# A decoder layer on one core: norm powers split, geometry and one relational block moved, banks and copies handed between VectorE and ScalarE

## The edit

`query_power` makes the inverse query norms in two instructions, heads 0 to 3 (8 columns) first, then the other 12 heads (24 columns), and `biases` waits for the part it needs; `biases` of the next sequence's pair 0 comes ahead of VectorE's last sum. `geometry` moves from the wait for the LayerNorm power to behind the evictions of relational 5, and the first eviction of relational 2 takes its place. Relational 6 is issued ahead of the first cross query projection, constant part last, and the second projection (`XQ[1]`) uses the bank of the values. The transposed null shares (`pn_t`) are copied by ScalarE, no longer by VectorE, and ScalarE's last sine comes after them. The step at which VectorE scales part 2 of the distances moves from 7 to 8. In the cross attention ScalarE copies both halves of every pair with an odd number, and VectorE none of them.

```diff
@@ -209,20 +209,20 @@
 
 
 
-        SPARE, TRANSPOSED = 4, (5, 6)
+        SPARE, TRANSPOSED, VALUES = 4, (5, 6), 7
         USES = ([("a", 5), ("a", 6)] + [("a", SPARE)] * 5
-                + [("v", 0), ("v", 1)] + [("v", 2)] + [("v", 5), ("v", 6)] + [("v", SPARE)]
+                + [("v", 0), ("v", 1)] + [("a", 2)] + [("v", 5), ("v", 6)] + [("v", SPARE)]
                 + [("v", 2), ("v", 3)] + [("v", 0), ("v", 1)] + [("v", 5), ("v", 6)]
-                + [("a", SPARE)] + [("v", 2), ("v", 3)] + [("a", SPARE)] + [("v", 0), ("v", 1)]
-                + [("a", SPARE)] + [("v", 5), ("v", 6)] + [("a", SPARE), ("a", 5)]
+                + [("a", SPARE)] + [("v", 2), ("v", 3)] + [("v", 0), ("v", 1)] + [("a", SPARE)]
+                + [("a", VALUES)] + [("v", 5), ("v", 6)] + [("a", SPARE), ("a", 5)]
                 + [("a", SPARE)] * 6 + [("a", 0), ("a", 1)]
                 + [("v", 1), ("v", 0)]
                 + [("v", SPARE)])
         RING, BANK = [who for who, _ in USES], [bank for _, bank in USES]
         XK, XV = (0, 1, 2, 3), (4, 6, 5, 30)
-        REL = (7, 10, 13, 15, 17, 20, 23, 26)
+        REL = (7, 10, 13, 15, 17, 20, 22, 26)
         PNT, OUT1, X1T = 9, 12, 19
-        XQ = (22, 25, 28, 29)
+        XQ = (24, 25, 28, 29)
         KV, XNT, KT, SS, SST, OUT2 = 31, 32, 37, 38, 39, 40
         QRY = (33, 34, 35, 36)
 
@@ -246,7 +246,13 @@
         def bank_of(u):
             if BANK[u] in TRANSPOSED:
                 return psT[:, TRANSPOSED.index(BANK[u]), :]
+            if BANK[u] == VALUES:
+                return psO[:, 0, :]
             return psS[:, BANK[u], :] if BANK[u] < SPARE else psO[:, 1, :]
+
+        def copied_by_vector(b, i):
+
+            return b * (CH + CH // 2) + (i + 1 if i < CH else CH + (i - CH) // 2 + 1)
 
         def place_of(c):
 
@@ -487,7 +493,7 @@
                         pe.wait_ge(s_ring_a, taken(b, XQ[3]))
                     if i >= 1:
                         pe.wait_ge(s_pta, b * NPAIR + i)
-                        pe.wait_ge(s_ptv, b * NPAIR + i)
+                        pe.wait_ge(s_ptv, copied_by_vector(b, i - 1))
                     for hh in range(2):
                         if first == 0:
                             places = ((0, 0, 0), (1, 0, P), (1, 1, 2 * P))
@@ -501,7 +507,7 @@
                 def values(p, first):
                     i = first + p
                     pe.wait_ge(s_pta, b * NPAIR + i + 1)
-                    pe.wait_ge(s_ptv, b * NPAIR + i + 1)
+                    pe.wait_ge(s_ptv, copied_by_vector(b, i))
                     if p >= 1:
                         pe.wait_ge(s_ot if first == 0 else s_ota, b * CH + p)
                     for j in range(NT):
@@ -578,7 +584,7 @@
                 first_out(6)
                 relational(1, True)
                 first_out(7)
-                pe.wait_ge(s_ring_v, taken(b, PNT))
+                pe.wait_ge(s_ring_a, taken(b, PNT))
                 for t in range(NT):
                     mm = nc.tensor.matmul(bank_of(OUT1)[:, t * D:(t + 1) * D], pn_t[:, t, :], vw[:, :], start=False,
                                           stop=(t == NT - 1))
@@ -595,11 +601,11 @@
                                                  x1[:, t, k * P:(k + 1) * P], ident[:, :])
                 mm.then_inc(s_ring, 1)
                 relational(5, True)
+                relational(6, False)
                 if b == 0:
                     pe.wait_ge(s_w2, 16 * LOADS_W2)
                 pe.wait_ge(s_ring_a, taken(b, X1T))
                 project(b, XQ[0], xwq, 0, xc_t)
-                relational(6, True)
                 project(b, XQ[1], xwq, 1, xc_t)
                 relational(7, True)
 
@@ -800,10 +806,10 @@
                 return bank_of(u)
 
 
-            LN1_POW, LN0_POW, KEY_POW, QUERY_POW, LN2_POW = 1, 2, 3, 4, 5
+            LN1_POW, LN0_POW, KEY_POW, QUERY_POW, LN2_POW = 1, 2, 3, 4, 6
 
             def powers(b, which):
-                return which - 1 if isinstance(b, int) and b < 0 else 3 + 5 * b + which
+                return which - 1 if isinstance(b, int) and b < 0 else 4 + 6 * b + which
 
 
             def geometry(b, then):
@@ -893,8 +899,8 @@
                      nc.vector.tensor_reduce(nmx[:, p, 2:4], two[:, :, n:n + NULLS + S], AX.X, ALU.max, negate=True))
 
             def biases(b, p):
-                if p == 0:
-                    dve.wait_ge(s_rstd, powers(b - 1, QUERY_POW))
+                if p < 2:
+                    dve.wait_ge(s_rstd, powers(b - 1, QUERY_POW) + p)
                 nc.vector.tensor_tensor(sbias[:, p, :].rearrange("p (t h) -> p t h", t=NT),
                                         nmx[:, p, :].rearrange("p (t h) -> p t h", t=NT),
                                         q_r[:, :, place_of(p):place_of(p) + 2], ALU.mult).then_inc(s_bias, 1)
@@ -930,16 +936,26 @@
                         nc.vector.tensor_copy(o_t[:, s - 3, :], psO[:, 0, 0:S]).then_inc(s_ot, 1)
                     if s == 1:
                         log_widths(b - 1, then)
-                    if s in (1, 4, 7):
-                        scaled(b - 1, s // 3, then)
-                    if s in (2, 5, 8):
-                        whole_turns(b - 1, s // 3, 0, then)
-                    if s in (3, 6, 8):
-                        whole_turns(b - 1, min(s // 3 - 1, 1) if s < 8 else 2, 1, then)
-                    if s == CH + 1:
+                    if s == 1:
+                        scaled(b - 1, 0, then)
+                    if s == 2:
+                        whole_turns(b - 1, 0, 0, then)
+                    if s == 3:
+                        whole_turns(b - 1, 0, 1, then)
+                    if s == 4:
+                        scaled(b - 1, 1, then)
+                    if s == 5:
+                        whole_turns(b - 1, 1, 0, then)
+                    if s == 6:
+                        whole_turns(b - 1, 1, 1, then)
+                    if s == 8:
+                        scaled(b - 1, 2, then)
+                        whole_turns(b - 1, 2, 0, then)
+                        whole_turns(b - 1, 2, 1, then)
+                    if s == 9:
                         scaled(b - 1, 3, then)
                         whole_turns(b - 1, 3, 0, then)
-                    if s == CH + 2:
+                    if s == 10:
                         whole_turns(b - 1, 3, 1, then)
                         if b >= 1:
                             dve.wait_ge(s_rstd, powers(b - 1, LN2_POW))
@@ -947,26 +963,23 @@
 
                 for half in range(2):
                     relational(0, half)
-                o = bank(b, PNT)
-                nc.vector.tensor_copy(pn_t[:, :, :].rearrange("p t s -> p (t s)"), o[0:H * NULLS, 0:S]).then_inc(s_ring_v, 1)
                 for half in range(2):
                     relational(1, half)
                 o = bank(b, OUT1)
+                if b >= 1:
+                    dve.wait_ge(s_seq, b + 1)
                 nc.vector.tensor_tensor(x1[:, :, :], x_in, o.rearrange("p (t d) -> p t d", t=NT), ALU.add).then_inc(s_ring_v, 1)
                 dve.wait_ge(s_ring_v, taken(b, OUT1))
                 statistics(x1, then)
-                if last:
-                    relational(2, 0)
-                else:
-                    geometry(b, then)
+                relational(2, 0)
                 dve.wait_ge(s_rstd, powers(b, LN1_POW))
                 normalise([x1[:, t, :] for t in range(NT)], x1).then_inc(s_x1, 1)
-                if not last:
-                    relational(2, 0)
                 relational(2, 1)
                 for n in (3, 4, 5):
                     for half in range(2):
                         relational(n, half)
+                    if not last and n == 5:
+                        geometry(b, then)
                 then(nc.vector.tensor_tensor(x1[:, :, :], x1[:, :, :], bo[:, :].unsqueeze(1).broadcast_to([P, NT, D]), ALU.add))
                 if not last:
                     token_statistics(b, then)
@@ -996,7 +1009,7 @@
                                     psum_e[:, i, 2 * t + hh:2 * t + hh + 1]))
                         then(*steps)
                         nc.vector.reciprocal(rec[:, i, :], psum_e[:, i, :]).then_inc(s_rec, 1)
-                    if 2 <= s < CH + 2:
+                    if 2 <= s < CH + 2 and s % 2 == 0:
                         take_probs(CH + s - 2, 4 * P)
                     if not last:
                         if s == 4:
@@ -1013,6 +1026,7 @@
                     distance_floor(b, 2)
                     distance_floor(b, 3)
                     largest(b + 1, 0, then)
+                    biases(b + 1, 0)
 
 
                 dve.wait_ge(s_ring, out2(b, last))
@@ -1023,8 +1037,6 @@
                 if last:
                     dve.wait_ge(s_rstd, powers(b, LN1_POW + 1))
                     normalise([x2[:, NT * b + t, :] for t in range(NT)], x1).then_inc(s_seq, 1)
-                else:
-                    biases(b + 1, 0)
                 assert last or links[0] == LINKS1, links[0]
 
 
@@ -1270,7 +1282,8 @@
```

(14 more changed lines are left out.)

## What the kernel has to compute

```python
# 1: self attention, 16 heads of 64, one shared key/value head, two null keys, q and k of norm 1, causal with a free prefix of 64
q = l2norm(layer_norm(x) @ Wq) * q_scale;  k = l2norm([null_k, x @ Wk]) * k_scale
x = layernorm(x + softmax(mask(8 * q @ k.T)) @ [null_v, x @ Wv] @ Wout)
# 2: cross attention with a geometric weight for each pair of boxes
pos = 100 * log(clip(|cx_i - cx_j| / w_i, 1e-3)), ..., log(w_i / w_j), ...
g = relu([sin(pos * dim_mat), cos(pos * dim_mat)] @ Wg.T + bg)
x = layernorm(x + softmax(log(clip(g, 1e-6)) + (x @ Wq.T + bq) @ (ctx @ Wk.T + bk).T / 8) @ (ctx @ Wv.T + bv) @ Wo.T + bo)
# 3: eight binary trees of depth 7: sign(logits) picks a path, only nodes on it contribute
logits = x @ W_in.T + b_in
x = layernorm(x + (silu(logits) * on_path(logits > 0)) @ W_out.T)
```

## The kernel as it stood

| | |
|---|---|
| time, median of 3 runs | 1184.13 us (1183.73 to 1184.95) |
| the profiled execution | 1184.41 us, span 1182.6 us |
| granted TensorE clock, mean | 0.991 |
| TensorE matmuls (PE) busy | 1118.9 us, 95% |
| VectorE (DVE) busy | 841.8 us, 71% |
| ScalarE (ACT) busy | 648.0 us, 55% |
| GpSimd (POOL) busy | 348.4 us, 29% |
| chain that ended last | PE 69%, DVE 12%, POOL 9%, issue 5%, ACT 3%, DMA 1% |

### One profiled run, no edit

The page is one execution under the profiler, slowest core; times in us unless marked ns, Lnnn a source line. Parts: engine busy times, 40 slices in busy tenths (PEclk is TensorE's granted clock), DMA queues, the critical chain, the costliest instruction groups (busy, mean ns, idle before and its releaser), DMA issues.

```text
span 1182.6 us, 19491 instructions
## 1 busy us (share of the span) xinstructions
PE 1118.9 (95%) x7089; PEld 779.1 (66%) x7105; DVE 841.8 (71%) x1980; ACT 648.0 (55%) x1546; POOL 348.4 (29%) x435
## 2 busy tenths in 40 slices
PE   4799999999999999999999999999998899999997
PEld 3467766676767676767766776767675566666665
DVE  5988788878886889688878878887878333434343
ACT  5864774668386747664685668476736212121211
POOL 0431453245134504541553235234514100000000
PEclk9899999999999999999999999999999899999999
DMA  7211100100010001000100100010021000000000
GB/s 279 71 27 33 27 1 10 40 10 2 10 40 10 1 10 50 1 2 12 48 1 2 50 10 1 10 31 1 1 80 70 1 1 0 18 1 18 1 18 18
DMA packets 14648, 30.04 MB, mean 25 GB/s; under 512 B 4762, under 2 KB 8346, under 8 KB 12954
## 3 DMA queue, kind: packets, MB, share of 16 engines
q1 hardware_dynamic: 14554, 28.80, 8.0%
HBM read 25.03 MB, written 3.77 MB: 24 GB/s over the span
## 4 chain that ended last, share of the span: by engine, by line
PE 69%; DVE 12%; POOL 9%; issue 5%; ACT 3%; DMA 1%; SPq 0%; another core or an unknown queue 0%; POOLq 0%; DVEq 0%; ACTq 0%
PE psO L365 9%; PE psO L516 9%; PE psT L498 8%; PE psS L724 8%; PE psO L749 7%; PE psO L532 6%; PE psS L620 5%; POOL q_r L1472 4%; POOL ee L1495 4%; PE psO L525 4%; PE psS L437 2%; PE psS L467 2%; POOL pn L1495 2%; DVE g L916 2%; DVE ee L994 2%
## 5 line engine op out<-in xcount | busy, mean ns | idle before, releaser
L1495 POOL TENSOR_TENSOR ee<-ee,rec 128x512 f32<-128x512 f32 (+1 forms) x256 | 236.2, 933 | 192.3 <-DVE rec L998 192.3
L498 PE MATMUL psT<-ident,ee 128*128 128x128 f32 x896 | 121.4, 276 | 22.1 <-POOL ee L1495 17.3
L498 PEld LDWEIGHTS psT<-ident,ee 128*128 128x128 f32 x896 | 102.0, 141 | 60.4 <-POOL ee L1495 35.1
L1313 ACT ACTIVATE ee<-psS,sbias,q_r 128x130 f32<-128x130 f32 (+1 forms) x256 | 129.3, 526 | 20.7 <-DVE sbias L898 20.6
L1451 ACT ACTIVATE g<-psS,inb 128x512 f32<-128x512 f32 x64 | 44.0, 689 | 169.2 <-DVE g L1165 157.8
L516 PE MATMUL psO<-pt,v 128*64 128x256 f32 (+1 forms) x1024 | 125.1, 365 | 0.0
L910 DVE COPY pt<-psT 128x512 f32<-128x512 f32 (+1 forms) x128 | 78.6, 614 | 61.0 <-PE psT L498 60.0
L724 PE MATMUL psS<-g,w_a 128*128 128x512 f32 x256 | 118.0, 605 | 0.9 <-ACT g L1441 0.9
L749 PE MATMUL psO<-w_b,g 128*128 128x256 f32 x512 | 115.6, 379 | 0.0
L994 DVE CUSTOM_DVE_ANT_0 ee<-ee,g 128x256 f32<-128x256 f32 x256 | 106.0, 468 | 6.0 <-ACT ee L1353 6.0
L749 PEld LDWEIGHTS psO<-w_b,g 128*128 128x128 f32 x512 | 97.3, 190 | 16.1
(11 more groups left out here) (179 smaller groups left out, 2130.1 us busy)
## 6 DMA issues: line engine op xcount, KB each, us to landing
w_b<-lr_d SPq DMA_DIRECT2D x24, 192.0 KB
inb<-in_x SPq DMA_DIRECT2D x8, 256.0 KB, 2.6
inb<-in_x_t SPq DMA_DIRECT2D x8, 256.0 KB, 2.7
inb<-in_box_i SPq DMA_DIRECT2D x8, 256.0 KB, 3.5
inb<-in_ctx_t SPq DMA_DIRECT2D x8, 256.0 KB, 2.7
w_a<-in_w_in SPq DMA_DIRECT2D x1, 2048.0 KB, 8.7
w_b<-in_w SPq DMA_DIRECT2D x1, 2048.0 KB, 8.0
out<-g SPq DMA_DIRECT2D x16, 128.0 KB, 1.8
```

Source lines behind the costliest of these rows:

```text
L498: mm = nc.tensor.transpose(psT[:, hh, lo:lo + P], src, ident[:, :])
L1313: nc.scalar.activation(ee[:, s % 3, t, hh, 0:n], psS[:, 2 * (s % 2) + hh, lo:lo + n], ACT.Exp, bias=sbias[:, s, j:j + 1], scale=q_r[:, t, ...
L1495: return nc.gpsimd.tensor_tensor(dst, ee[:, i % 3, t, :, lo:lo + n], rec[:, i, 2 * t:2 * t + 2].unsqueeze(2).broadcast_to([P, 2, n]), ALU. ...
```

## Forecast, written ahead of the run

TensorE, busy 95% of the span, was taken as the bound, so only its waits could come back: 4.0 + 3.8 - 1.0 = 6.8 us, giving 1177.3 us, range 1172.5 to 1184.5 us.

## On the chip

Run time went down by 1.3%.

| | before | after |
|---|---|---|
| time, median | 1184.16 us (1183.73 to 1184.95, 4 runs) | 1168.46 us (1168.31 to 1169.50, 4 runs) |
| span of the profiled execution | 1182.6 us | 1166.7 us |
| granted TensorE clock | 0.991 | 0.990 |
| PE / DVE / ACT / POOL busy | 95 / 71 / 55 / 29% | 96 / 70 / 57 / 29% |
| one sequence in the steady part | 111.51 us | 109.27 us |

The ratio is 0.9868, 95% interval 0.9851 to 0.9886: 15.7 us faster. The last row is the distance between two successive sums of the query norms on TensorE, of which there is one at each border between sequences. It is the same to 0.02 us at all six steady distances of a trace, so it shows differences that the scatter of the times (about 1 us) would blur. A sequence is 2.24 us shorter, and six such distances make 13.5 us.

The account below looks back on a forecast made before the run.

Parts of the forecast that it names:

- The sum: Whole kernel: 4.0 us from the query-norm power plus 3.8 us from relational waits minus 1.0 us for stalls, 6.8 us.
- the forecast's chain: Ahead of the seventh transposes: 0.97 us hangs on VectorE's step 6 whole turns, next maxima and seventh reciprocal, so it stays.
- forecast 3.8 us: Relational matmuls: their 7 waits for a bank, 3.8 us in total, all go away.
- forecast 4.0 us: Start of the next sequence: waits of 0.35 and 0.22 us go, 0.57 us seven times, as exponentials start some 3 us earlier.
- The 3.3 us wait at the start of the run: TensorE's first wait for exponentials, inside 5.7 us of score waits: stays, the power being done long before the first bias.
- forecast a cost of 1.0 us: Cross steps: double copies add an estimated 0.5 us each on ScalarE, mostly hidden behind projections; 1 us kept for occasional stalls.

Follow-up runs that it names:

- the cut: Changed kernel with part 2's scaling back at step 7 and every scaling of the distances cut into two instructions of 512 columns: 1172.04 us, ratio 0.9902.

## Afterwards

### Why the forecast had the direction and less than half of the size

The forecast was 1177.3 us, 6.8 us faster, in a range down to 1172.5 us; the kernel took 1168.46 us, 15.7 us faster. TensorE bounds the kernel, as forecast, and only time on TensorE came back. What a part of the change is worth is told below by the kernel with that part put back, against 1168.46 us; these differences are uncertain by 0.6 to 1 us. The sum failed in its method: it went through the waits in TensorE's list and priced only those that it had traced to a part of the change. Two parts of the change that it gave nothing are worth about 6 us together.

**The main cause of the miss: VectorE's scaling of part 2 of the distances moved from step 7 to step 8, forecast 0, measured 3.7 us.** The step that failed is a wait put down to the wrong work. The forecast read the 0.97 us for which TensorE stands ahead of the transposes of pair 6 as VectorE's whole turns, maxima and reciprocal in a row, which the change leaves in place, and concluded that the wait stays. Between that chain and the transposes GpSimd multiplies out the shares of pair 6, and there the trace of the kernel before holds the answer in its own rows:

```profile
632.39 0.61 POOL L1495 TENSOR_TENSOR ee<-ee,rec 128x256 f32<-128x256 f32 x1
632.96 1.22 POOL L1495 TENSOR_TENSOR pn<-ee,rec 128x4 f32<-128x4 f32 x1
...
632.84 1.28 DVE L831 SCALAR_TENSOR_TENSOR feat<-feat,fconst,kl_i 128x1024 f32<-128x1024 f32 x1
```

The share of the null keys, a product of 4 columns that takes 0.20 us for the same pair when VectorE's scaling is not beside it, takes 1.22 us here and ends 0.06 us behind that scaling, which reads two tensors from SBUF. With only this scaling put back at step 7 the share takes 1.22 us again, a sequence 0.55 us more, and the kernel 1172.11 us instead of 1168.46. The Trainium skill, page SBUF — State Buffer, section SBUF: two separate sides, calls the port pair that VectorE and GpSimd share an exclusive lock, taken for a whole instruction by whichever starts first, a VectorE operation with two SBUF inputs among others, while the other engine blocks. By that rule the share cannot end before VectorE's instruction, and the traces agree: VectorE starts 0.12 and 0.11 us ahead of the share, and the share ends 0.06 and 0.05 us behind VectorE. The stall did not go altogether but fell from 0.97 to 0.41 us: ScalarE's copy of pair 5 now ends last, and it stands behind exponentials that waited 1.76 us for VectorE's bias. So for these 0.41 us the forecast's chain holds, by the trace; no run tested it.

The same hold stands untouched at the first pair of a sequence, in both kernels. In the changed one:

```profile
596.73 1.67 DVE L837 SCALAR_TENSOR_TENSOR feat<-feat,fconst,kl_i 128x1024 f32<-128x1024 f32 x1
...
597.28 1.18 POOL L1515 TENSOR_TENSOR pn<-ee,rec 128x4 f32<-128x4 f32 x1
```

The share of 512 columns behind it ends at 599.44 us and TensorE's first transposes start at 599.50, so this hold lies right ahead of them too. Nobody moved the scaling there, and what that would give back is not shown.

**The relational order, not in the sum at all, measured 2.0 us.** In the changed kernel relational block 6 comes ahead of the first cross query projection, with its distances right behind those of block 5, and the two projections stand together. The forecast looked for waits, and there was none. With the order alone put back the kernel took 1170.51 us, and a sequence 0.31 us more, with no new idle time on TensorE. The same matmuls take 8.44 us when relational blocks and projections alternate and 8.00 us when like stand beside like. Relational distances use 64 rows of the array, the constant part 75 rows in bf16, and projections 128 rows. The Trainium skill, page TensorEngine Tiling (Array Packing), section Key Properties, says that a change of the tiling mode drains the engine. That fits the sign, if the 64-row matmuls count as such a mode, which no run here shows, and the runs don't tell the row layout from the data type or from the change of weights, and which of them costs the time stays open.

**Geometry moved out of the wait for the LayerNorm power, and the first eviction of relational 2 ahead of the normalisation, forecast 3.8 us, measured 3.4 us.** Right, in mechanism and in size. Before, VectorE's normalisation began 1.6 us behind the variance because geometry's seven instructions stood there; now it begins 0.8 us behind it, when GpSimd's power ends:

```profile
640.22 0.74 DVE L800 TENSOR_SCALAR x<-x,ln_m,ln_r 128x256 f32<-128x256 f32 x2 [0.22 <-POOL ln_r L1488]
```

With geometry put back the kernel took 1171.85 us and 3.8 us of waits returned. The list of waits did not show that this stretch of TensorE loses 0.72 us and not the 0.55 us listed, and that some 0.15 us of it is lost again at the first cross scores; the two nearly cancel.

**The power of the query norms split in two, with the first bias ahead of VectorE's last sum, forecast 4.0 us, measured 3.0 us.** With one power and the bias in its old place the kernel took 1171.44 us, a sequence 0.55 us more, and TensorE stood again for 0.34 us ahead of a score matmul and 0.23 us ahead of the first transposes. The size of 0.57 us a sequence was right (seven times 0.55 us would be 3.9 us, where the times gave 3.0), but the reason given for it was too generous. The exponentials were to start 3 us earlier; they start 0.54 us earlier (10.70 against 11.24 us behind the last cross transposes). The first 8 columns take 2.56 us and not the estimated 1.8 us, and, more to the point, ScalarE itself is then the last: from the copy of pair 7 over two table loads of 1.28 us and five logarithms to the first exponential it never idles. That the two stalls went nevertheless shows that 0.54 us was enough. The 3.3 us wait at the start of the run stayed, as forecast.

**ScalarE's copies of both halves of the odd cross pairs, forecast a cost of 1.0 us, measured 2.9 us, and at another place.** The forecast kept it for stalls among the cross steps. There is no new one there in the changed kernel. The cost lies at the border: the copy of pair 7 takes 1.02 instead of 0.59 us at the head of ScalarE's chain to the next exponentials, which the split power had just made the one that ends last. With the copies put back the kernel took 1165.58 us. So this part of the change makes the kernel slower than it would be without it; in the kernel before ScalarE idled 0.97 us at this very point, and with power and bias put back and the double copy kept the exponentials start 11.24 us behind the last cross transposes, exactly as before, so there the copy costs nothing.

The sum of the parts that were undone one by one, in us a sequence: scaling 0.55, power with bias 0.55, geometry 0.52, order 0.31, together 1.93 of the 2.24 between the two kernels. The double copies don't enter it, since against the kernel before they cost nothing; against the changed kernel without them they cost 0.36. In the times it is 3.7, 3.0, 3.4 and 2.0 us, together 12.1 of the 15.7 us; no run assigns the rest. Part of it is the 0.1 to 0.15 us that geometry and order, each put back alone, both regain at the same cross scores. The copy of the null shares, handed to ScalarE, was not run by itself, and the 0.1 us around it in the traces is only argued to be its doing; nor was the other bank of the second projection.

### What to carry to other kernels

Where a tiny instruction is slow in one place only, look at what the neighbouring engine runs in just those nanoseconds, before following the chain further up; and move the long instruction rather than cut it: here the cut handed the wait on. List every moved line of a diff and price it, also where no wait names it: a busy engine can hide time in its order of work. When a wait is removed, find the engine that is last next, since work placed on that one was free before and is not now.

### What the runs showed of the hardware that was not expected

- VectorE's two-input instruction of 1024 columns holds GpSimd until it ends: a 4-column product started just behind it takes 1.22 instead of 0.20 us. Two instructions of 512 columns held two products, 0.69 us (0.20 alone) and 1.54 us (1.04 alone).
- It works the other way too: the rounding of 512 columns (a `tensor_scalar` from SBUF to SBUF) took VectorE 1.04 to 1.28 us beside a share of GpSimd's that had started ahead of it, ending 0.28 us behind that share each time, and 0.42 us with GpSimd idle, in the kernel before. The first row below stands at the head of VectorE's chain to the maxima of pair 7; what the hold costs there was not tested.

```profile
629.16 1.04 DVE L838 TENSOR_SCALAR xn<-feat 128x512 f32<-128x512 f32 x1
...
637.29 0.42 DVE L838 TENSOR_SCALAR xn<-feat 128x512 f32<-128x512 f32 x1
```

- GpSimd's power takes 2.56 us for 8 columns, 4.24 us for 24 and 6.36 us for 32: cutting it in two costs 0.4 us of GpSimd, and the small part takes more than its share of the columns. The two parts also read and write their columns in strides, the whole one in a row, and the runs don't separate the two.
- Two groups of matmuls of one kind side by side save 0.20 us against the same groups with others between them (16 and 16 distance matmuls 1.98 against 2.18 us, 8 and 8 of the projections 3.46 against 3.66 us), and the profile counts that time as busy.
- An early wait can cost more than it gives: the early bias with the unsplit power made a sequence 0.74 us longer than the late bias with the same power (110.56 against 109.82 us).
